# A centring matrix on TensorE in the tail, and two pieces of the head in another order

**Profiler page.** One profiled execution on the slowest core, in us unless ns is written; L12 is line 12 of the kernel. 1 busy time (PEld: TensorE's weight loads), 2 busy tenths in 40 slices (PEclk: granted clock), 3 DMA queues, 4 the chain that ended last, 5 costly groups with the idle time before them and its releaser, 6 DMA issues.

```text
span 301.4 us, 5992 instructions
## 1 busy us (share of the span) xinstructions
PE 282.2 (94%) x1958; PEld 228.4 (76%) x1958; DVE 229.4 (76%) x580; ACT 217.3 (72%) x574; POOL 118.3 (39%) x215
## 2 busy tenths in 40 slices
PE   5897999999999999999999995899999999999991
PEld 5886878787777878777778763588788887887880
DVE  2898697867467767468774739788999989399986
ACT  3767667877477776578774959669998877768960
POOL 2796395533235424235242468954311013010001
PEclk9999999999999999999999999999999999999997
DMA  7910600000000000000000020233121110221221
GB/s 214 390 67 1 207 7 2 0 2 0 2 0 0 0 0 0 0 0 0 0 0 0 2 72 0 79 132 128 49 65 43 36 35 0 71 70 39 70 70 35
DMA packets 7763, 14.23 MB, mean 47 GB/s; under 512 B 944, under 2 KB 1968, under 8 KB 7744
## 3 DMA queue, kind: packets, MB, share of 16 engines
q1 hardware_dynamic: 7456, 13.67, 14.0%
q10 hardware_dynamic: 288, 0.32, 0.3%
HBM read 13.43 MB, written 0.56 MB: 46 GB/s over the span
## 4 chain that ended last, share of the span: by engine, by line
PE 75%; DVE 14%; ACT 5%; issue 2%; POOL 1%; DMA 1%; SPq 1%; DVEq 0%; ACTq 0%; POOLq 0%
PE Rb L623 21%; PE S L623 14%; PE Tb L896 11%; PE Ob L676 9%; PE Tb L663 8%; PE S L651 8%; DVE QK L959 2%; PE Tb L623 1%; DVE big L959 1%; ACT Pr L457 1%; DMA V<-in_wq 1%; DVE xn L981 1%; DVE xn L974 1%; ACT V L589 1%; PE Rb L783 1%
## 5 line engine op out<-in xcount | busy, mean ns | idle before, releaser
L314 POOL TENSOR_SCALAR Pr<-Pr,rden 128x256 f32<-128x256 f32 x128 | 58.9, 479 | 89.6 <-DVE rden L1058 89.6
L457 ACT ACTIVATE Pr<-S,nm 128x256 f32<-128x256 f32 x128 | 58.8, 479 | 0.0
L589 ACT ACTIVATE V<-S,cols_sb 128x512 f32<-128x512 f32 x64 | 43.4, 690 | 12.6 <-PE S L623 7.5
L623 PE MATMUL S<-xn2T,big 128*128 128x512 f32 x192 | 46.5, 391 | 0.0
L959 DVE TENSOR_TENSOR QK<-V,QK 128x512 fp32r<-128x512 f32 x64 | 41.7, 698 | 4.4 <-ACT QK L595 4.3
L896 PE MATMUL Tb<-QK,big 128*128 128x512 f32 x180 | 43.7, 392 | 0.0
L623 PEld LDWEIGHTS S<-xn2T,big 128*128 128x128 f32 x192 | 35.8, 188 | 7.3
L1046 DVE TENSOR_REDUCE mx<-S 128x4 f32<-128x1024 f32 x32 | 39.1, 1223 | 2.2 <-PE S L651 0.8
L896 PEld LDWEIGHTS Tb<-QK,big 128*128 128x128 f32 x180 | 33.5, 188 | 7.3 <-issue 0.3
L595 ACT ACTIVATE QK<-V 128x512 fp32r<-128x512 f32 x64 | 38.8, 636 | 0.0
L663 PE MATMUL Tb<-ident,Pr 128*128 128x128 f32 x256 | 33.7, 274 | 3.4 <-POOL Pr L314 3.4
(11 more groups left out here) (166 smaller groups left out, 416.0 us busy)
## 6 DMA issues: line engine op xcount, KB each, us to landing
Wraw<-in_w_t SPq DMA_DIRECT2D x16, 256.0 KB, 2.9
Pr<-cw_scratch SPq DMA_DIRECT2D x16, 256.0 KB, 3.2
Wraw<-in_wv SPq DMA_DIRECT2D x2, 512.0 KB, 8.4
PT<-in_wk SPq DMA_DIRECT2D x1, 768.0 KB, 6.6
acc<-in_wout SPq DMA_DIRECT2D x1, 512.0 KB, 9.6
V<-in_wq SPq DMA_DIRECT2D x1, 384.0 KB, 5.0
x_sb<-in_x SPq DMA_DIRECT2D x1, 384.0 KB, 7.0
yT<-in_ctx_t SPq DMA_DIRECT2D x1, 384.0 KB, 7.9
```

The source lines that it names most:

```text
L314: last = pool.tensor_scalar(Pr[:, p % 2, h, q, :], Pr[:, p % 2, h, q, :], rden[:, p % 4, h * QT + q:h * QT + q + 1], 1.0, ALU.mult, ALU.mult)
L457: last = act.activation(Pr[:, p % 2, h, q, :], S[:, p % 2, h, q * M:(q + 1) * M], ACT.Exp, bias=nm[:, p % 4, i:i + 1], scale=SCALE, accum_ ...
L589: act.activation(Hf[:, f, :], Hb[f], ACT.Gelu, bias=b1_sb[:, place(u)[0] * FC + f:place(u)[0] * FC + f + 1]).then_inc(gelu_done, 1)
L623: last = pe.matmul(dst, a, b_, start=n == 0, stop=n == len(steps) - 1)
```

**Old kernel.**

| what | us |
|---|---|
| time, median of 3 runs | 303.85 (303.38 to 305.39) |
| the profiled execution's own time | 303.29 |
| span of its profile | 301.4 |
| TensorE products busy | 282.2 (94%) |
| VectorE busy | 229.4 (76%) |
| ScalarE busy | 217.3 (72%) |
| GpSimd busy | 118.3 (39%) |

**Computes.**

```python
def attention(x, context):                     # x is normalised before
    q, k, v = x @ Wq, context @ Wk, context @ Wv      # 16 heads of 64
    k, v = prepend(null_kv[0], k), prepend(null_kv[1], v)
    out = softmax(q * 64 ** -0.5 @ k.T) @ v
    return layernorm(out @ Wout) * ln_scale + ln_bias # eps 1e-6

def experts(h):                                # h is normalised before
    w = softmax(top2(h @ router_w.T + router_b))
    out = sum(w[e] * (gelu(h @ w1[e].T + b1[e]) @ w2[e].T + b2[e]) for e in range(8))
    out = out + h
    mu, var = mean(out), mean((out - mu) ** 2)
    return (out - mu) * rsqrt(var + 1e-12) * ln_w + ln_b

x = x + attention(layernorm(x), ctx_2048)      # layernorm without weights, eps 1e-5
x = x + experts(layernorm(x))
```

**Patch.** In the tail a matrix centre = (identity - 1/128) times the layer norm's weight by column is made once by VectorE, in the memory of a tile that is no longer used. For each of the last two ends TensorE transposes the sum as before, for the statistics, and multiplies the same sum by centre into a bank of its own; VectorE's two passes (subtract the mean and multiply by the weight; multiply by rstd and add the residual) become one. The second half of the last product goes to the bank Ob in place of Tb's first. In the head, GpSimd's second context piece stands behind the first scaling and the second Wv piece, and VectorE's low part of Wk's second piece (768 columns) is made in two parts, of 256 and of 512 columns, the later one behind the low part of the first batch's second pair. TensorE waits for it ahead of the fifth pair's projection.

```diff
--- before.py
+++ after.py
@@ -106,6 +106,7 @@
         b1_sb, b2_sb, rw_f, nv_col = (cols_sb[:, a:b] for a, b in ((0, E * FC), (E * FC, E * FC + E),
                                                                    (E * FC + E, E * FC + 2 * E), (COLS - 1, COLS)))
         NVB = sb("NVB", [P, PAIRS, HEADS])
+        centre = NVB[:, :, :].rearrange("p c h -> p (c h)")
         NKf = sb("NKf", [P, HEADS])
         NK_s = sb("NK_s", [P, 2, HEADS], F32R)
         NW = sb("NW", [HEADS, DIM])
@@ -161,6 +162,9 @@
 
         ENDS = [(range(0, CT), Ob), (range(CT, CT + 2), Rb), (range(CT + 2, TILES), S[:, 0, 0, :])]
 
+        CENTRED = [S[:, 0, 1, :], S[:, 1, 0, :]]
+        LAST = [Tb[:, 1, :], Ob]
+
 
         ld_x0, ld_x, ld_ctx0, ld_ctx1, ld_wout, ld_small = (
             sem(n) for n in ("ld_x0", "ld_x", "ld_ctx0", "ld_ctx1", "ld_wout", "ld_small"))
@@ -180,8 +184,8 @@
         out_mm, y_sb = sem("out_mm"), sem("y_sb")
         nvb_ok, nw_mm, nw_sb, pnT_mm, pnT_sb, x1_ok, xn2_ok, xn2T_mm, xn2T_hi, xn2T_lo, y_mm = (
             sem(n) for n in ("nvb_ok", "nw_mm", "nw_sb", "pnT_mm", "pnT_sb", "x1_ok", "xn2_ok", "xn2T_mm", "xn2T_hi", "xn2T_lo", "y_mm"))
-        rw_lo, lg_mm, lg_ok, gap_ok, ge_ok, cw_ok, cwT_mm, cwT_ok, accT_mm, res_ok, dve_link, h_hi3 = (
-            sem(n) for n in ("rw_lo", "lg_mm", "lg_ok", "gap_ok", "ge_ok", "cw_ok", "cwT_mm", "cwT_ok", "accT_mm", "res_ok", "dve_link", "h_hi3"))
+        rw_lo, lg_mm, lg_ok, gap_ok, ge_ok, cw_ok, cwT_mm, cwT_ok, accT_mm, res_ok, dve_link, centre_ok, accC_mm = (
+            sem(n) for n in ("rw_lo", "lg_mm", "lg_ok", "gap_ok", "ge_ok", "cw_ok", "cwT_mm", "cwT_ok", "accT_mm", "res_ok", "dve_link", "centre_ok", "accC_mm"))
         acc_ok, xb_ok = sem("acc_ok"), sem("xb_ok")
         cw_st, cwB_ok = sem("cw_st"), [sem("cwB_ok0"), sem("cwB_ok1")]
         wraw_ok = [sem(f"wraw_ok{i}") for i in range(RAW)]
@@ -327,9 +331,9 @@
             ctx_part(0)
             pool.wait_ge(var_ok, 2)
             pool.tensor_tensor(rstd[:, QT:TILES], ve[:, QT:TILES], mhalf[:, QT:TILES], ALU.pow).then_inc(rstd_ok, 1)
-            ctx_part(1)
             scale(0, 0)
             wv_part(1)
+            ctx_part(1)
             scale(0, 1)
             scale(0, 2)
 
@@ -719,6 +723,7 @@
             qk(0, 2, lead_banks[2])
             qk(0, 3, lead_banks[3])
             scores(0, 1, 1)
+            pe.wait_ge(wk_lo, 3)
             qk(0, 4, lead_banks[4])
             pe.wait_ge(qk_lo, 3)
             qk(0, 5, lead_banks[5])
@@ -904,16 +909,28 @@
                 for t in ts:
                     last = pe.transpose(bank[:, (t - ts[0]) * P:(t - ts[0] + 1) * P], acc[:, t * P:(t + 1) * P], ident[:, :])
                 last.then_inc(accT_mm, 1)
+                if n:
+
+                    bank = CENTRED[n - 1]
+                    pe.wait_ge(centre_ok, 1)
+                    for t in ts:
+                        last = pe.matmul(bank[:, (t - ts[0]) * P:(t - ts[0] + 1) * P], acc[:, t * P:(t + 1) * P], centre,
+                                         start=True, stop=True)
+                    last.then_inc(accC_mm, 1)
 
             def last_down(n):
 
                 cols = slice(n * CH // 2, (n + 1) * CH // 2)
-                pe.wait_ge(y_part, 2 * E - 2 + n)
+                if n == 0:
+                    pe.wait_ge(y_part, 2 * E - 2)
+                else:
+                    pe.wait_ge(accT_mm, 1)
+                    pe.wait_ge(res_ok, 1)
                 steps = [(f, x_, y_) for f in range(FC) for x_, y_ in SPLIT]
                 for i, (f, x_, y_) in enumerate(steps):
                     if n == 0 and i % len(SPLIT) == 0:
                         pe.wait_ge(h_lo, FC * (2 * E - 1) + f + 1)
-                    last = pe.matmul(Yb[1 - n][:, 0:CH // 2], Ws[:, E - 1, 1, x_, f * P:(f + 1) * P],
+                    last = pe.matmul(LAST[n][:, 0:CH // 2], Ws[:, E - 1, 1, x_, f * P:(f + 1) * P],
                                      Hs[:, y_, FC + f, cols], start=i == 0, stop=i == len(steps) - 1)
                 last.then_inc(w2_done, 1)
 
@@ -991,9 +1008,10 @@
                 dve.wait_ge(wq_hi, h + 1)
                 lo_part(wq_s[:, 1, PART[h]], wq_raw[:, PART[h]], wq_s[:, 0, PART[h]]).then_inc(wq_lo, 1)
 
-            def wk_part(h):
+            def wk_part(h, cols=None):
+                cols = cols or PART[h]
                 dve.wait_ge(wk_hi, h + 1)
-                lo_part(wk_s[:, 1, :, PART[h]], wk_raw[:, :, PART[h]], wk_s[:, 0, :, PART[h]]).then_inc(wk_lo, 1)
+                lo_part(wk_s[:, 1, :, cols], wk_raw[:, :, cols], wk_s[:, 0, :, cols]).then_inc(wk_lo, 1)
 
             def null_key():
 
@@ -1073,10 +1091,11 @@
 
             qk_part(0, 0, lead_banks[0])
             null_key()
-            wk_part(1)
+            wk_part(1, slice(2 * P, 4 * P))
 
             null_keys(range(QT))
             qk_part(0, 1, lead_banks[1])
+            wk_part(1, slice(4 * P, INNER))
             maxima((0, 0), None)
             dve.wait_ge(ld_x, 16)
             statistics(x_sb[:, QT:TILES, :], list(range(QT, TILES)), EPS_PRE)
@@ -1260,7 +1279,7 @@
                 dve.wait_ge(w2_done, 2 * E + n)
                 dve.wait_ge(y_done, 2 * E - 1 + n)
                 dve.wait_ge(cwB_ok[1], 16 * E)
-                dve.scalar_tensor_tensor(tmp[:, cols], Yb[1 - n][:, 0:CH // 2], b2_sb[:, E - 1:E], cwB[:, 1, cols],
+                dve.scalar_tensor_tensor(tmp[:, cols], LAST[n][:, 0:CH // 2], b2_sb[:, E - 1:E], cwB[:, 1, cols],
                                          ALU.add, ALU.mult).then_inc(y_part, 1)
                 dve.wait_ge(y_part, 2 * E + n)
                 mine = acc[:, CH + n * CH // 2:CH + (n + 1) * CH // 2]
@@ -1273,6 +1292,21 @@
             def sum_statistics(n):
                 dve.wait_ge(accT_mm, n + 1)
                 statistics(sums(n), ENDS[n][0], EPS_MOE)
+
+            def centring():
+
+                dve.scalar_tensor_tensor(centre, ident[:, :], 1.0 / DIM, l2w, ALU.subtract, ALU.mult).then_inc(centre_ok, 1)
+
+            def last_result(n):
+                ts = ENDS[n][0]
+                bank = CENTRED[n - 1]
+                dve.wait_ge(accC_mm, n)
+                dve.wait_ge(rstd_ok, NORMS + 1 + 2 * len(GROUPS) + n)
+                dve.wait_ge(xb_ok, 2)
+                for i, t in enumerate(ts):
+                    last = dve.scalar_tensor_tensor(y_att[:, t, :], bank[:, i * DIM:(i + 1) * DIM], rstd[:, t:t + 1], x_sb[:, t, :],
+                                                    ALU.mult, ALU.add)
+                last.then_inc(res_ok, 1)
 
             def scaled_sums(n):
                 ts = ENDS[n][0]
@@ -1322,13 +1356,13 @@
                 elif u == 10:
                     scaled_sums(0)
                     result(0)
+                    centring()
             last_gated(0)
             last_gated(1)
             for n in (1, 2):
                 sum_statistics(n)
             for n in (1, 2):
-                scaled_sums(n)
-                result(n)
+                last_result(n)
 
 
 # ---- launch: one core ----
```

**Outcome.** New time over old: 0.9958, so close to no change.

The changed kernel takes 303.48 us (median of 21 runs, 301.95 to 307.18) against 304.59 us (21 runs) for the kernel before, measured beside it: ratio 0.9958, 95% interval 0.9941 to 0.9975, so 0.4% or about 1.3 us faster (0.8 to 1.8). The ratio leaves out the one slow run of the 21, that of 307.18 us, and this is the run of the first profile. In a second set of runs, taken with the experiments, it was 302.06 us (6 runs) to 304.55 (26 runs), ratio 0.9925 (0.9895 to 0.9954). The prediction was 302.1 us from 303.85, 1.75 us faster.

What follows compares the result with a forecast made beforehand. The prediction took TensorE to bound the kernel between head and tail, with VectorE pacing the head. From 303.85 us it took 0.9 off in the head and 0.85 in the tail: 302.1 us, range 300.8 to 303.5.

Steps and rivals of the forecast that it cites:

- Tail: End of kernel: one fused step of two tiles right after GpSimd's last power ends at 298.35, not 299.22; minus 0.85 us.
- Free bank for the last half product: Tail, last product: the free bank brings nothing, since VectorE, not TensorE, is the later there.
- Context piece of GpSimd moved behind the first scaling: Head: six VectorE normalisations fall from 2.90 to about 1.2 us without GpSimd beside them; 1.7 us back before the value product.
- Low part of Wk's second piece made by VectorE in two parts: Head: VectorE idles some 0.4 us, then the 1.1 us second part stands ahead of the maxima; 0.8 us lost.
- Slack at the piece's new place: Near 30 to 32 us, where the moved piece falls, VectorE and the second scaling have over a microsecond of slack.
- Net of the head: Head, paced by VectorE: normalisations' gain of 1.7 us less the Wk split's 0.8 us; net minus 0.9 us.
- The strongest way to slower: Split delays maxima beyond the normalisations' gain, moved piece holds up VectorE and second scaling; head loses 2 us, total 305.0 us.

Runs made afterwards that it cites:

- the first profile: Whole change against the kernel before, TensorE at half clock from about 9 to 16 us; its run took 307.18 us, profile span 305.2 us.
- the second profile of the changed kernel: Whole change run again, unaltered, against the kernel before, for a profile with TensorE's clock undisturbed in the head; 302.06 us, ratio 0.9925.

**Why the prediction was right, and where its terms were off.**

The change makes the kernel faster by 0.4% (ratio 0.9958, interval 0.9941 to 0.9975), and the main cause lies in two places that its stages show: the tail gives 0.86 us, and moving GpSimd's context piece away from VectorE's normalisations gives 1.27 us, of which splitting Wk's low part takes 0.55 back. The sum is about 1.6 us, within what the time allows (0.8 to 1.8 us; in the second set of runs, ratio 0.9925, 1.4 to 3.2 us). The forecast was 1.75 us. "Value product" below is TensorE's product of the context that gives attention its values, the first work behind the head.

- **Tail: predicted 0.85 us, measured 0.86.** VectorE's last two passes, one of which subtracted the mean and one of which applied rstd, were the last steps; now one pass of 0.61 us starts 0.09 us after GpSimd's last power. From VectorE's last low part of the hidden units to the start of the last result it takes 7.39 or 7.40 us in place of 8.25, in every profile with the new tail. With the tail changed alone the kernel took 303.88 us against 304.55, ratio 0.9969. The products with the centring matrix (0.61 us for two tiles) end while VectorE takes the statistics.
- **Free bank for the last half product: predicted nothing, no gain seen.** VectorE takes the two halves of the last product 1.03 us apart before and 1.04 after, and its own two steps on the first half take 0.90 us of that. It is the later engine there. The bank was not tried by itself.
- **Context piece of GpSimd moved behind the first scaling: the mechanism held, the size was too large (predicted 1.7 us, measured 1.27).** The piece ran beside six normalisations and made them 2.90 us in place of 1.63. I had taken 1.2 us for them alone, from two that lie on the chain for 0.40 us. But a stretch of the chain ends where the next engine is released and leaves out the end of the last instruction: in the timeline the same two are 0.60 us. The saving passed in full to TensorE's first value product: from VectorE's last null-key step to it the kernel takes 15.21 us with the piece moved, 16.48 with it in place. That GpSimd's presence is the reason is shown by a twin of the piece put back at the old place, with nothing waiting for it: 2.88 us again, and the stretch up to the value product back from 15.21 to 16.46 us.
- The Trainium skill, SBUF — State Buffer, section "Who interferes with whom", says that VectorE and GpSimd share a pair of SBUF ports and that `tensor_scalar`, in a mode that uses two ports, contends with GpSimd, the loser being blocked for a whole instruction. The trace agrees in kind: the normalisations, `tensor_scalar` from SBUF to SBUF, grow, and GpSimd's piece keeps its 2.1 us. The growth is 1.27 us beside 2.1 us of GpSimd's work, so not all of that time was lost to VectorE. In which mode these instructions ran, and that the ports are the reason, no run here shows.
- **Low part of Wk's second piece made by VectorE in two parts: the mechanism held, the size was too large (predicted a loss of 0.8 us, measured 0.53 alone and 0.55 within the change).** The whole low part had covered TensorE's null-key product; with only its first third there, VectorE idles 0.39 us, and the other two thirds (1.41 us beside GpSimd) stand ahead of the maxima, which come 0.75 us later. I had stopped the sum there. Further on the variance step took 0.17 us in place of 0.35, by the timing because another piece of GpSimd's had ended by then (20.29 us, the step at 20.67), so that the loss at the value product is 0.5 us. The times of whole runs do not resolve it: with the split alone 304.35 us to 304.55, ratio 0.9997 (0.9975 to 1.002), and the change with and without it 302.06 and 302.18 us. That it costs time rests on the stages of the profiles.
- **Slack at the piece's new place: as predicted.** It lengthens one small step of VectorE (0.78 or 0.99 us in place of about 0.16), and VectorE's idle time for TensorE's transposes falls from 1.48 to 0.75 us, but stays above zero. GpSimd's second scaling starts 0.7 us later behind the value product (3.16 us, 2.45 before), but the next value product comes 9.49 us behind the first, 9.50 before: the slack takes it up.
- **Net of the head: predicted 0.9 us, measured 0.73.** Gain and loss were both taken too large (1.7 for 1.27, 0.8 for 0.55), and the misses partly cancelled, so that the net came out near by luck in part. The strongest way to slower, that the split costs more than the move brings, did not come about: 0.55 us is less than half of 1.27.

**What to carry to other kernels.**

When VectorE is on the critical path and works from SBUF to SBUF, look at what GpSimd does beside it: work of GpSimd's with slack belongs beside VectorE's reads of PSUM or its idle time. Here the maxima, read from PSUM, took 1.21 us beside the moved piece and 1.22 without it, while small steps from SBUF grew from about 0.16 us to as much as 0.99. Before a piece is split to bring its first part forward, ask what the whole piece was covering; here it filled the wait for another engine's product. Where the gain is below half a per cent, measure the stage between two anchors around the edit in several profiles, as the time of a run carries clock dips from elsewhere.

**What the runs showed of the hardware.**

- The time up to the first edit differs from run to run by up to 3 us with the same code: the anchor ahead of the edits lies at 13.41 us in one profile of the changed kernel and at 16.41 in another. In the latter TensorE's granted clock was 0.50 from 10 to 14 us, after a stretch (6 to 8 us) in which it was busy for 0.20 us of 2; in the former it was 1.00 from 10 to 14 us. How much of the 3 us is the clock's stays open.
- Near the end of attention TensorE's clock dips in some profiles. In the second profile of the changed kernel eight products with the values take 1.97 us there, elsewhere 1.01, and the mean clock is 0.83 from 184 to 194 us (pieces of its chain: start us, us, what):

```profile
187.31 1.97 PE Ob L680 x8
191.05 1.01 PE Ob L680 x8
```

  In the profile with the tail alone the mean clock was 0.83 from 174 to 184 us, and from the value product to VectorE's last low parts of the hidden units it took 261.44 us, against 260.32 to 260.35 in the three profiles of changed kernels without a dip: 1.1 us. In the second profile of the changed kernel, with 260.46 us, the dip cost only 0.1. The kernel with the tail changed alone has no change ahead of its dip, so the dip isn't the change's doing.
- The Trainium skill, TensorE: Matmul & The Clock Gate, section "What's actually happening", says that the number of products run at the lower clock varies between runs of one kernel; the two profiles of the changed kernel agree: from 10 to 14 us the one ran at the lower clock, the other at full clock.
